# Closing a head pair's last softmax columns in the next pair's block

**Profiler page.** How to read it: one execution, slowest core, us unless ns; L and a number is a source line. 1 busy time by engine, 2 the same in 40 slices (tenths; PEclk the granted TensorE clock), 3 DMA queues, 4 the chain that set the end, 5 groups by cost and what they waited for, 6 DMA issues and landing times. The chain is left out here.

```text
span 2148.9 us, 17703 instructions; the slowest of 8 cores (2123.6 to 2148.9 us)
## 1 busy us (share of the span) xinstructions
PE 1548.1 (72%) x5640; PEld 415.7 (19%) x5640; DVE 568.7 (26%) x911; ACT 554.0 (26%) x609; POOL 97.7 (5%) x108
## 2 busy tenths in 40 slices
PE   2089998349428859589695885969868396289994
PEld 0022222013102212122121221212211031022221
DVE  3322211553130412314124141230411135410211
ACT  1222232100003423333333332333434101233220
POOL 1100000000100100001000010000100000100000
PEclk9588898759755858657576685755855599598896
DMA  7400000201130010200101001010000203200003
GB/s 231 123 1 0 1 1 10 68 3 61 35 68 1 11 40 1 48 2 11 40 1 45 5 11 40 1 40 0 1 20 1 78 1 115 82 1 1 0 1 156
DMA packets 63652, 72.66 MB, mean 34 GB/s; under 512 B 20390, under 2 KB 51254, under 8 KB 61516
## 3 DMA queue, kind: packets, MB, share of 16 engines
q1 hardware_dynamic: 63564, 71.54, 11.6%
HBM read 50.49 MB, written 12.58 MB: 29 GB/s over the span
## 5 line engine op out<-in xcount | busy, mean ns | idle before, releaser
L668 ACT ACTIVATE pt<-p_big 128x1024 bf16<-128x1024 f32 (+3 forms) x320 | 286.2, 894 | 545.0 <-PE p_big L635 337.9
L629 PE MATMUL p_big<-qgA,kgA 65*128 65x512 bf16 (+3 forms) x320 | 150.6, 471 | 206.6 <-DMA kgB<-u_row 102.9
L531 ACT ACTIVATE hb<-p_big 128x1024 bf16<-128x1024 f32 x128 | 130.7, 1023 | 318.4 <-PE p_big L454 316.6
L452 PE MATMUL p_big<-pb,v1b 128*128 128x512 bf16 x512 | 162.0, 400 | 17.1 <-DVE pb L489 17.1
L590 PE MATMUL p_big<-pt,v_pair 128*64 128x512 bf16 (+3 forms) x320 | 159.3, 498 | 0.0
L593 PE MATMUL p_big<-pt,v_pair 128*64 128x512 bf16 (+3 forms) x320 | 158.6, 495 | 0.0
L635 PE MATMUL p_big<-qgB,kgB 65*128 65x512 bf16 (+3 forms) x320 | 157.2, 491 | 0.0
L586 PE MATMUL p_big<-pt,ones_bf 128*1 128x512 bf16 (+3 forms) x320 | 155.8, 487 | 0.0
L582 PE MATMUL p_big<-pt,ones_bf 128*1 128x512 bf16 (+3 forms) x320 | 146.7, 459 | 0.3
L462 PE MATMUL p_big<-hb,u2b 128*128 128x512 bf16 x512 | 137.7, 393 | 4.7 <-ACT hb L531 4.7
L454 PE MATMUL p_big<-r_ones,r_b 1*128 1x512 bf16 x256 | 102.3, 400 | 0.0
(11 more groups left out here) (140 smaller groups left out, 1606.7 us busy)
## 6 DMA issues: line engine op xcount, KB each, us to landing
wstage<-u SPq DMA_DIRECT2D x40, 256.0 KB, 5.2
wstage<-v SPq DMA_DIRECT2D x40, 256.0 KB, 4.4
x<-xT SPq DMA_DIRECT2D x8, 1024.0 KB
outT<-x SPq DMA_DIRECT2D x8, 1024.0 KB, 10.4
wstage<-vw SPq DMA_DIRECT2D x16, 256.0 KB
vscr<-vb_s SPq DMA_DIRECT2D x32, 128.0 KB
wst<-qw SPq DMA_DIRECT2D x8, 512.0 KB
wst<-kw SPq DMA_DIRECT2D x8, 512.0 KB
```

Of the source, the lines that this page charges most:

```text
L452: tensor.matmul(psl, v1b[:, rc, 128 * fc:128 * (fc + 1)], pb[:, c % 2, rc, :], start=(rc == 0), stop=False)
L531: ACT.inc(scalar.activation(hb[:, 2 * (fp % 2):2 * (fp % 2) + 2, :], psl.rearrange("p (a b) -> p a b", a=2), AF.Gelu_apprx_tanh))
L629: mm = tensor.matmul(p_big[:, 0:w], kgA[:, ksl], qgA[:, lo:hi], start=True, stop=not first)
L668: ch["XA"].inc(scalar.activation(pt[:, :, i % 2, 0:w], p_big[:, 0:1024].rearrange("p (a b) -> p a b", a=2)[:, :, 0:w], AF.Exp))
```

**Timings so far.**

| what | value |
|---|---|
| time, median of 2 runs | 2156.69 us (2151.6 to 2161.78) |
| the profiled execution | 2150.57 us |
| span of its slowest core, core 4 | 2148.9 us (all cores 2123.6 to 2148.9) |
| TensorE busy | 1548.1 us, 72% |
| VectorE, ScalarE busy | 568.7 us, 554.0 us |
| mean granted clock of TensorE, core 4 | 0.742 |
| granted clock, 1545 to 1562 us, end of a pair | 1.00 |
| granted clock, 1562 to 1570 us, seam | 0.72 |
| granted clock, 1570 to 1580 us, seam | 0.50 |
| granted clock, 1450 to 1490 us, start of a pair | 0.50 |
| granted clock, 1500 to 1520 us, middle of a pair | 1.00 |
| one step, score to score, at clock 1.00 (from 1550.15 us) | 1.86 us |
| one step, score to score, at clock 0.50 (from 1581.44 us) | 2.45 us |

**Task.**

```python
x = x + 0.5 * ffn(layernorm(x))          # ffn: gelu((x@U1)@V1 + b1) @ U2 @ V2 + b2
x = x + attn(layernorm(x))               # attn below
x = x + 0.5 * ffn(layernorm(x))

logits = einsum('bqhd,bkhd->bhqk', q, k) / sqrt(64)
logits = where(causal, -1e5, logits)     # causal: above the diagonal
attn   = einsum('bhqk,bkhd->bqhd', softmax(logits), v)
return einsum('bqhd,hdm->bqm', attn, O_w) + O_b
```

**Change tried.** For every pair but the last, the closing of chunk 3 moves from the end of the pair's block to the start of the next pair's block: `emit_rd` is the first thing ScalarE does there, `hilo`, `rdbcp` and `evac` the first that VectorE does. TensorE broadcasts after its wait for the six copies and before the first score, and holds the first score until the copy out of `p_big[:, 0:512]` is done. The waits on the counters `LN`, `BC`, `TP` and `DR` are moved on by what the deferred closing adds to them.

```diff
+            prev = (p > 0)
+            off_ln = 2 if prev else 0
+            off_bc = 3 if prev else 0
+            off_tp = 1 if prev else 0
+            off_dr = 1 if prev else 0
...
+                    if c == 0 and kt == 0 and prev:
+                        tensor.wait_ge(ch["LN"].h, ln0 + 2)
                     if c == 3 and kt == 0:
-                        tensor.wait_ge(ch["LN"].h, ln0 + 1)
+                        if prev:
+                            tensor.wait_ge(ch["DR"].h, dr0 + 1)
+                        tensor.wait_ge(ch["LN"].h, ln0 + off_ln + 1)
...
                 def _(tensor):
                     tensor.wait_ge(DMX.h, dmx0 + 96)
                     tensor.wait_ge(LSL[4].h, v_mark)
+                    if prev:
+                        emit_bc(tensor, bc0, True)
...
                     emit_avd(tensor, N2 - 1)
-                    emit_bc(tensor, 3)
+                    if last:
+                        emit_bc(tensor, bc0 + off_bc + 9, False)
...
                 @blk.scalar
                 def _(scalar):
+                    if prev:
+                        emit_rd(scalar, 3, tail=True)
...
-                    emit_rd(scalar, 3)
+                    if last:
+                        emit_rd(scalar, 3)
...
+                    def evac(c, tail=False):
+                        if tail:
+                            vector.wait_ge(ch["BC"].h, bc0 + 3)
+                            ch["DR"].inc(vector.tensor_tensor(
+                                attn_fm[:, p - 1, 1536:2048],
+                                p_big2[:, 1536:2048], rdb[:, :], OP.mult))
+                            return
...
+                    if prev:
+                        hilo(3, tail=True); rdbcp(3, tail=True); evac(3, tail=True)
...
-                    hilo(3); rdbcp(3); evac(3)
+                    if last:
+                        hilo(3); rdbcp(3); evac(3)
```

More of the change, by code:

```diff
@@ L564, in emit_attn_pair @@
                 act0, ld0, row0, dmx0 = ACT.v, LD.v, ROW.v, DMX.v
-                aux = (emit_attn_aux_begin(p + 1, ct, ch, dr0=dr0, ln0=ln0,
+                aux = (emit_attn_aux_begin(p + 1, ct, ch, dr0=dr0 + off_dr,
+                                           ln0=ln0 + off_ln,
                                            act0=act0, dmx_gate=dmx0 + 96, xa0=xa0)
@@ L596, in emit_avd, with emit_bc @@
                     ch["AV"].inc(mm)
-                def emit_bc(tensor, c):
-                    tensor.wait_ge(ch["BC"].h, bc0 + 3 * c + 2)
+                def emit_bc(tensor, base, protect):
+                    tensor.wait_ge(ch["BC"].h, base + 2)
                     mm = None
@@ L608, in emit_bc @@
                     ch["TP"].inc(mm)
-                    if c < 3:
-                        tensor.wait_ge(ch["BC"].h, bc0 + 3 * c + 3)
+                    if protect:
+                        tensor.wait_ge(ch["BC"].h, base + 3)
                 v_mark = (LSL[4].v + 16) if p == 0 else ct["v_marks"][p]
@@ L626, in _ @@
                         c_bc = ICR.get(i - 6)
-                        if c_bc is not None:
-                            emit_bc(tensor, c_bc)
+                        if c_bc is not None and c_bc < 3:
+                            emit_bc(tensor, bc0 + off_bc + 3 * c_bc, True)
                         mm = tensor.matmul(p_big[:, 0:w], kgA[:, ksl], qgA[:, lo:hi],
@@ L644, in _, with emit_rd @@
                     emit_avd(tensor, N2 - 1)
-                    emit_bc(tensor, 3)
[L647 to L650, removed]
+                    if last:
+                        emit_bc(tensor, bc0 + off_bc + 9, False)
+                def emit_rd(scalar, c, tail=False):
+                    if not tail:
+                        scalar.wait_ge(ch["AV"].h, av0 + IC[c] + 1)
+                        if c >= 1:
+                            scalar.wait_ge(ch["BC"].h, bc0 + off_bc + 3 * (c - 1) + 2)
+                        elif prev:
+                            scalar.wait_ge(ch["BC"].h, bc0 + 2)
                     base = 32 * c if c < 3 else 0
@@ L676, in _, with hilo @@
                             aux["act_tail"](scalar)
-                    emit_rd(scalar, 3)
+                    if last:
+                        emit_rd(scalar, 3)
                 @blk.vector
                 def _(vector):
[L681 to L684, removed]
+                    def hilo(c, tail=False):
+                        if tail:
+                            vector.wait_ge(ch["LN"].h, ln0 + 2)
+                        else:
+                            vector.wait_ge(ch["LN"].h, ln0 + off_ln + 2 * (c + 1))
+                            vector.wait_ge(ch["TP"].h, tp0 + off_tp + c)
                         r = ch["BC"].inc(vector.tensor_copy(rdsb2[0:1, 0, :, :],
@@ L689, in hilo, with rdbcp @@
                                                           rdsb2[0:1, 0, :, :], OP.subtract))
[L691 to L694, removed]
-                        ch["BC"].inc(vector.tensor_copy(rdb[:, :], p_big[:, 0:512]))
-                    def evac(c):
+                    def rdbcp(c, tail=False):
+                        if tail:
+                            vector.wait_ge(ch["TP"].h, tp0 + 1)
+                        else:
+                            vector.wait_ge(ch["TP"].h, tp0 + off_tp + c + 1)
+                            vector.wait_ge(ch["DR"].h, dr0 + off_dr + c)
+                        ch["BC"].inc(vector.tensor_copy(rdb[:, :], p_big[:, 0:512]))
+                    def evac(c, tail=False):
+                        if tail:
+                            vector.wait_ge(ch["BC"].h, bc0 + 3)
[3 more added lines that the diff above has]
+                            return
                         vector.wait_ge(ch["AV"].h, av0 + IC[c] + 1)
-                        vector.wait_ge(ch["BC"].h, bc0 + 3 * c + 3)
+                        vector.wait_ge(ch["BC"].h, bc0 + off_bc + 3 * c + 3)
                         ch["DR"].inc(vector.tensor_tensor(
```

**After the run.** The edit saved 2.1% of the run time.

The changed kernel takes 2113.91 us (median of 11 runs) against 2153.85 us for the kernel before (10 runs, taken beside it). The ratio is 0.9793 with a 95% interval of 0.9756 to 0.983, a gain of 44.6 us (0.0207 x 2153.85), between 37 and 53 us by the interval. Every ratio here is taken over the fast runs alone, without those in which one die ran longer at a lower granted clock, and so it can differ from the ratio of the two medians (0.9815 here). The forecast was 2111 us. The gain is clear of noise; whether it is over or under 2% is not, since the interval holds both.

A forecast was written before the change was run, and what follows sets the result against it. TensorE's standstill between head pairs, two waits in series, was taken as the limit where the change acts: 5.5 plus 1.3, 6.8 us a seam, 47 for seven, 2156.7 to 2109; 2 us off the gain gives 2111, between 2098 and 2128.

The forecast's parts named there:

- The issue: At the seam between head pairs, q/k copies issued about 0.34 us after the last attention matmul, at 1562.5, landing for 1570.05.
- The closing up to the split: Under the copies at the seam: table load, ScalarE's two passes and VectorE's split, done by about 1568.2, before the copies land.
- Broadcast and copy: At the seam, 1566.92 to 1569.00, 2.1 us, stay in series because the scores overwrite the same PSUM columns.
- The table load: ScalarE's 1.28 us load at the seam runs under the copies, bringing the exp another 1.3 us earlier.
- The first score: First score of the next pair after the seam comes at 1572.2 instead of 1577.68, 5.5 us earlier.
- the spread of the cores: Allowance on the whole kernel's time: 2 us taken off the forecast gain.
- a gain of over 2%: Whole kernel faster than 2113.6 us, chance 0.55; within 2% had 0.43, slower 0.02.
- its strongest danger: After the seam, a further 35 us of each pair at clock 0.50: 12 us a pair lost, about 2190 us; slower 0.02.
- The reason given: At the seam, the clock falls within the pause's first microseconds and 8 us of pause remain, so no clock change expected.

**Why the prediction was right.**

The forecast was 2111 us, between 2098 and 2128; 2113.91 us was measured against 2153.85 us, and by the ratio of 0.9793 the gain is 44.6 us.

**The main cause: two waits that stood in series now run side by side.** Before, the old pair's last softmax columns were closed (ScalarE's Ln and Exp, VectorE's split, broadcast, copy, multiply: 7.6 us), the block ended, and only then were the six q/k copies issued, which held the first score for another 7.6 us. After, the copies are issued 0.35 us behind the last attention matmul and the closing runs under them. On the mean of eight cores and seven seams, the time from that matmul to the score of the second step of the next pair fell from 19.25 us to 12.75 us; seven times 6.50 us is 45.5 us, and 44.6 us were measured (interval 0.9756 to 0.983, 37 to 53 us). With the copies issued early in the old block instead, and the closing left where it was, the kernel gained 43.7 us, although the table load stayed on the path there: the overlap gives the gain, from whichever side it is made. With the copies of the changed kernel held back until the split was done, the seams grew by 5.62 us each, and half the gain was lost (22.6 us left, 8 to 37 us by the interval).

**The sum held term by term.** The forecast was made up of these terms for each seam:

- The issue was forecast 0.34 us behind the last matmul and came at 0.34 to 0.36 us.
- The closing up to the split was forecast to end before the copies land. It ended at 5.9 us behind the last matmul, the copies released TensorE at 8.2 us.
- Broadcast and copy were forecast to stay in series at 2.1 us. They took 2.0 us; with the broadcast put ahead of the wait for the copies, the seam shrank by 2.02 us and the gain was 14.6 us greater (2094.14 us against 2152.75 us), though the intervals of the two gains overlap.
- The table load was forecast to leave the path for 1.3 us a seam. Moved alone, in the kernel before, it gave 9.7 us (4 to 16 us by the interval), against 7 x 1.28 = 9.0 us. The Trainium skill (ScalarE: Activation LUTs, What ACT_TABLE_LOAD costs) states about 1283 ns for the load and about 1380 ns more for a drain, for every switch to a different table set. The trace agrees on the first, 1.28 us, and shows no second part: the exp came 1.3 us earlier, from 2.6 to 1.3 us behind the first score, not 2.7 us. Whether this load switches to another set no row tells.
- The first score was forecast 5.5 us earlier, and came 5.3 us earlier on core 4, whose seam the forecast was read from, and 5.2 us on the mean of all seams. The forecast took 7.55 us for the copies, from the first issue to TensorE's release, out of one seam; on core 4 they then took 7.84 us, and on the mean 7.74 us before and 7.90 us after. That is 2 of the 47 us.

The Trainium skill (DMA: Bandwidth & Descriptors, Rules for kernel authors) says to issue a DMA early, compute, and wait on its semaphore late. By that rule the copies should leave first. The trace agrees: the 5.9 us of closing up to the split lie wholly beneath the 7.84 us of the copies.

**The nearness of the total is partly luck.** The seven seams were forecast at 47 us and gave 45.5; 2 us were then taken off for the spread of the cores, a term that nothing measured. Forecast and measured gain, 45.7 and 44.6 us, lie closer together than the interval of 37 to 53 us could have promised. The prediction gave a gain of over 2% a chance of 0.55; the interval leaves that open.

**The clock neither gave nor took.** The prediction named as its strongest danger that the altered seam would keep a further 35 us of each pair at the granted clock of 0.50, at 12 us a pair (35 us at 1.86 us a step, each 0.59 us longer, is 11 us). It did not: the stretches, the same work in every kernel, from the score of a pair's second step to the pair's last attention matmul, took 113.40 us before and 113.62 us after, with a spread over the cores of more than 1 us, and the profile of the granted clock along them is the same (0.57, 0.55 before and 0.55, 0.53 after in the second and third ten microseconds, 1.00 in the sixth of both). The reason given, that the clock falls in the first microseconds of the pause and the pause left is still long enough, is in line with the trace (the clock is at 0.50 when the first scores come, in both) but was not tested by itself.

**What was not foreseen is a second-order effect.** With seams of other shapes the stretches did change: 112.3 us with the copies held back, 114.5 us with the copies early in the old block, against 113.4 us. With the copies held back, the clock was granted at 0.69 in the second ten microseconds of a stretch, against 0.57: a spell near full clock came there in 25 of 48 stretches, against 10 of 48. With the early copies it was 0.57 and 0.55 in the tenth and eleventh, against 0.76 and 0.81. The stretches account for 8 of the 9 us by which the early copies gained less than their seams say (43.7 us for 52.4). Of the 17 us by which holding the copies back cost less than its seams say (22 us for 39) they account for 8; the other 9 us lie within that run's interval. What sets the clock there stays open: with the copies held back, filling 7.8 us of the pause with matmuls left both the clock in the stretches and the time as they were (2138.08 us against 2159.16 us, ratio 0.9908 with them, 0.9895 without). Those matmuls brought the clock to 1.00 inside the pause, and it was back at 0.50 after the 5.8 us of standstill that were left. The stretches come from one profiled execution of each kernel, and one stretch differs from another of the same kernel by 1.8 to 2.8 us (standard deviation), so differences of 1 us between the means of 48 are likely rather than certain.

**What to carry to other kernels.**

When a loop of blocks ends with a chain of small dependent steps and begins with transfers that need none of their results, issue the transfers first and run the chain under them. Which block the chain stands in mattered little here: 44.6 us with the chain in the new block, 43.7 us with the transfers in the old one. Look then at what the chain still shares with the new work: here a broadcast into the scores' PSUM columns was left behind the wait for the transfers, and putting it ahead took another 2.02 us off each seam, a third as much again as the whole change by the times (59.2 us against 44.6). The table load behind a block's start cost its full 1.28 us while the first activation waited for data; an activation that waited for nothing, put at the block's start, hid it (9.7 us by the ratio).

**What the runs showed of the hardware.**

- TensorE's granted clock ten to a hundred microseconds behind a seam differed with the shape of the seam, and the stretch of 113 us with it by up to 1.2 us on the mean of eight cores, in one profiled execution of each kernel. The sum of the seams alone missed the timed gain by 0 to 1 us in three of the seven altered kernels and by 7 to 16 us in the other four; the intervals of those gains are 6 to 18 us either way.
- 24 matmuls of 128 x 512 in a pause of 14 us, 7.8 us of TensorE at work, raised the granted clock from 0.50 to 1.00 some 5 us after the first of them; the 5.8 us of standstill behind them brought it back to 0.50 before the work went on, and the time did not differ measurably: ratio 0.9908 with them, 0.9895 without.
- Six copies within SBUF issued behind each other (four of 256 KB, two of 4 KB) take 7.7 us on the mean in the kernel before and 7.9 us in the changed one, from the first issue to the release of the engine that waits for all (7.5 to 8.2 us over the seams of these two). In the fastest kernel here this is what is left of the pause: 8.2 us from the last attention matmul to the first score.
- All 17 table loads on one core take 1.283 us, and the activation behind each starts 11 to 12 ns after its end; in the changed kernel the seven at the seams start 0.9 to 1.2 us behind ScalarE's last work.
